# Self-attention written out without loops: transposes and outputs placed between projections, first keys and values computed in its tail, one clip pass done as a relu on the ScalarE

**Profiler page.** One profiled execution on the slowest core, in us unless ns is written; L12 is line 12 of the kernel. 1 busy time (PEld: TensorE's weight loads), 2 busy tenths in 40 slices (PEclk: granted clock), 3 DMA queues, 4 the chain that ended last, 5 costly groups with the idle time before them and its releaser, 6 DMA issues. The chain is left out here.

```text
span 1382.8 us, 14921 instructions
## 1 busy us (share of the span) xinstructions
PE 1186.1 (86%) x5274; PEld 597.7 (43%) x5306; DVE 857.6 (62%) x1075; ACT 624.0 (45%) x1048; POOL 757.6 (55%) x420
## 2 busy tenths in 40 slices
PE   6989797855889999999999999988848888888875
PEld 2434343322534454444544545433215455455443
DVE  0758587872746666665566666644176776777662
ACT  0243223221246555465554655445424655655643
POOL 1010010100088988888898888879524655655651
PEclk9999798977899999999999999999989999999997
DMA  9465153415130111102130020040020000000000
GB/s 336 140 263 186 28 195 111 167 46 120 38 96 24 35 47 44 53 24 47 36 96 24 23 57 19 20 145 1 1 66 0 9 16 16 8 17 16 16 12 20
DMA packets 43735, 90.52 MB, mean 65 GB/s; under 512 B 6328, under 2 KB 22588, under 8 KB 43088
## 3 DMA queue, kind: packets, MB, share of 16 engines
q1 hardware_dynamic: 33904, 53.88, 13.5%
q0 software_dynamic: 6048, 32.25, 6.4%
q10 hardware_dynamic: 3712, 3.48, 0.8%
HBM read 59.15 MB, written 12.47 MB: 52 GB/s over the span
## 5 line engine op out<-in xcount | busy, mean ns | idle before, releaser
L736 POOL TENSOR_TENSOR c_acc<-c_acc,c_probs 128x1024 f32<-128x1024 f32 x186 | 435.8, 2383 | 9.6 <-ACT c_probs L784 8.9
L963 DVE TENSOR_REDUCE c_mx<-c_ps_mx 128x1 f32<-128x1024 f32 x256 | 303.9, 1212 | 173.2 <-PE c_ps_mx L883 171.5
L784 ACT ACTIVATE c_probs<-c_ps_s 128x512 f32<-128x512 f32 x512 | 295.3, 599 | 249.6 <-PE c_ps_s L894 238.2
L894 PE MATMUL c_ps_s<-c_q,c_k 128*128 128x512 f32 x512 | 275.3, 559 | 27.1 <-ACT c_probs L784 13.6
L278 PE MATMUL a_ps_qkv<-a_w_qkv,a_xT 128*128 128x512 f32 x384 | 178.6, 627 | 15.1 <-DMA a_xT<-in_xT_t 7.9
L883 PE MATMUL c_ps_mx<-c_k,c_q 101*128 101x512 f32 x512 | 169.7, 413 | 11.2 <-DMA c_q<-c_q_lo 9.5
L894 PEld LDWEIGHTS c_ps_s<-c_q,c_k 128*128 128x128 f32 x512 | 94.9, 191 | 188.8 <-ACT c_probs L784 110.3
L736 POOL TENSOR_TENSOR c_acc<-c_probs 128x1024 f32<-128x1024 f32 x32 | 75.3, 2379 | 126.9 <-PE c_ps_job L851 68.4
L907 PE MATMUL c_ps_pv<-c_probs,c_v 128*32 128x512 f32 x1024 | 139.0, 615 | 0.9 <-ACT c_probs L784 0.9
L278 PEld LDWEIGHTS a_ps_qkv<-a_w_qkv,a_xT 128*128 128x128 f32 x384 | 77.1, 203 | 112.7 <-issue 95.9
L883 PEld LDWEIGHTS c_ps_mx<-c_k,c_q 101*128 101x128 f32 x512 | 97.3, 195 | 51.8 <-issue 17.8
(11 more groups left out here) (161 smaller groups left out, 1721.1 us busy)
## 6 DMA issues: line engine op xcount, KB each, us to landing
a_w_raw<-in_w_ffn POOLq DMA_DIRECT2D x32, 768.0 KB, 6.2
ctxT<-in_ctxT SPq DMA_DIRECT2D x4, 2048.0 KB, 9.3
c_q<-c_q_hi SPq DMA_DIRECT2D x128, 64.0 KB
w_quantized<-a_w_ints POOLq DMA_DIRECT2D x18, 384.0 KB, 2.8
c_k<-c_k_hi SPq DMA_DIRECT2D x32, 128.0 KB
c_q<-c_q_lo SPq DMA_DIRECT2D x64, 64.0 KB
out<-f_res SPq DMA_DIRECT2D x16, 256.0 KB, 2.0
a_w_qkv<-in_w_qkv SPq DMA_DIRECT2D x3, 1024.0 KB, 11.5
```

The source lines that it names most:

```text
L736: nc.gpsimd.tensor_tensor(to, old, pair_tile(n), ALU.add).then_inc(summed, 1)
L784: nc.scalar.activation(exp_tile(n), ps_s[n % 2][:], ACT.Exp).then_inc(exp_done, 1)
L894: nc.tensor.matmul(ps_s[n % 2][:], k[:, g, kt * P:(kt + 1) * P], q[:, g, j, :], start=True, stop=True).then_inc(s_done, 1)
L963: nc.vector.tensor_reduce(out=mx[:, i % 2, m:m + 1], in_=ps_mx[m % 2][:], axis=AX.X, op=ALU.max).then_inc(mx_taken, 1)
```

**Old kernel.**

| | before |
|---|---|
| median of 3 runs | 1384.57 us |
| profiled execution | 1384.62 us, span 1382.8 us |
| TensorE busy | 1186.1 us (86%) |
| VectorE busy | 857.6 us (62%) |
| ScalarE busy | 624.0 us (45%) |
| GpSimd busy | 757.6 us (55%) |

**Reference program.**

```python
def self_attn(query, ...):                 # query is (4, 512, 512), read as (L, N, E): it attends over the 4, not the 512
    q = split_heads(query @ q_proj.T + q_bias) * scale          # 16 heads of 32
    k = split_heads(query @ k_proj.T + k_bias)
    v = split_heads(query @ v_proj.T + v_bias)
    attn = softmax(where(causal, q @ k.T, -10000.0))
    return (attn @ v) @ out_proj.T + out_bias
def cross_attn(query, ctx, mask, ...):     # 16 query heads, 4 key/value heads, ALiBi slopes, keys masked
    return softmax(mask(Q @ K.T / sqrt(dh) + m * rel)) @ V @ Wo
def weight_quant(w):
    scale = 1.0 / clip(mean(abs(w)), EPS)
    return clip(round(w * scale), -1.0, 1.0) / scale
def ffn(x, w_gate, w_up, w_down):          # act_quant is 8-bit, per token
    h = silu(bitlinear(x, w_gate)) * bitlinear(x, w_up)
    return bitlinear(fwht(h), w_down)
x = layernorm(x + self_attn(x)); x = layernorm(x + cross_attn(x, ctx)); x = layernorm(x + ffn(x))
```

**Modification.** The loops over tiles 2 and 3 are written out, so that each tile can have its own order. TensorE transposes rows 0 to 2 of the tile before between the projections of rows 0 and 1, and row 3 after those of row 1; after the last tile it alternates transposes and outputs, computes the first keys (into projection banks), and at the end the first values. VectorE's row b waits only for transpose b of the tile before. The clip's subtraction and one of its bounds become a relu pass of ScalarE over the chunk (max(w - MAGIC + 1, 0)), and VectorE does min and a subtraction in one pass. The last two clips come after the last norm. The tile that holds the raw weight chunks is allocated outside the stage, and cross-attention keeps its split keys, values and split queries in it. Four copies of the first query go from ScalarE's DMA queue.

```diff
 # ScalarE
@@ round_weights
+                    act.wait_ge(w_biased, 3 * (W_PER_TURN * (i - 2) + n) + 3)
+                    nc.scalar.activation(w, w, ACT.Relu, bias=unmagic[:, 0:1]).then_inc(w_clipped, 1)
...
-            with act.Fori(2, NT) as i:
-                transposed(i - 1)
-                round_weights(i, (0, 1))
-                exps(i, 1)
-                stds(i - 1)
-                round_weights(i, (2, 3))
-                exps(i, 2)
-                round_weights(i, (4, 5))
-                exps(i, 3)
-                round_weights(i, (6, 7))
-            transposed(NT - 1)
+            for i in range(2, NT):
+                for b in range(3):
+                    transposed(i - 1, b)
+                round_weights(i, (0,))
+                transposed(i - 1, 3)
+                exps(i, 1)
+                round_weights(i, (1, 2))
+                stds(i - 1)
+                round_weights(i, (3,))
+                exps(i, 2)
+                round_weights(i, (4, 5))
+                if i < NT - 1:
+                    exps(i, 3)
+                    round_weights(i, (6, 7))
+            for b in range(3):
+                transposed(NT - 1, b)
+            exps(NT - 1, 3)
+            round_weights(NT - 1, (6,))
+            act.wait_ge(w_done, W_CHUNKS - 2)
+            for c in range(2):
+                act.wait_ge(kv_done, c + 1)
+                nc.scalar.activation(k_hi[:, c * S:(c + 1) * S], ps_qkv[c][:], ACT.Copy).then_inc(keys_high, 1)
+            transposed(NT - 1, 3)
+            round_weights(NT - 1, (7,))
             stds(NT - 1)
+            for c in range(2):
+                act.wait_ge(kv_done, c + 3)
+                nc.scalar.copy(v[:, 0, 4 * c:4 * c + 4, :], ps_o[c][:].rearrange("p (k c) -> p k c", k=4)).then_inc(kv_split, 1)
+            act.wait_ge(kv_split, 4)
 # TensorE
+            def first_keys():
+                pe.wait_ge(ahead_in, 16 * 6)
+                pe.wait_ge(qkv_taken, 3 * B * NT)
+                for c in range(2):
+                    for n in range(KT):
+                        last = nc.tensor.matmul(ps_qkv[c][:], ahead["wk"][:, n, :], ahead["ctxT"][:, n, c * S:(c + 1) * S],
+                                                start=n == 0, stop=n == KT - 1)
+                    last.then_inc(kv_done, 1)
+
+            def first_values():
+                for c in range(2):
+                    pe.wait_ge(out_taken, B * (NT - 1) + c + 1)
+                    for t in range(4):
+                        for n in range(KT):
+                            last = nc.tensor.matmul(ps_o[c][:, t * P:(t + 1) * P],
+                                                    ahead["ctxT"][:, n, (4 * c + t) * P:(4 * c + t + 1) * P], ahead["wv"][:, n, :],
+                                                    start=n == 0, stop=n == KT - 1)
+                    last.then_inc(kv_done, 1)
+
+            def tile(i):
+                project(i, 0)
+                for b in range(3):
+                    transpose(i - 1, b)
+                project(i, 1)
+                transpose(i - 1, 3)
                 for b in range(B):
+                    output(i - 1, b)
+                project(i, 2)
+                project(i, 3)
...
-            with pe.Fori(2, NT) as i:
-                project(i, 0)
-                transpose(i - 1)
-                project(i, 1)
-                output(i - 1)
-                project(i, 2)
-                project(i, 3)
-            transpose(NT - 1)
-            output(NT - 1)
+            for i in range(2, NT):
+                tile(i)
+            for b in range(3):
+                transpose(NT - 1, b)
+                output(NT - 1, b)
+            first_keys()
+            transpose(NT - 1, 3)
+            output(NT - 1, 3)
+            first_values()
 # VectorE
                 if not first:
-                    dve.wait_ge(t_done, B * i)
+                    dve.wait_ge(t_done, B * (i - 1) + b + 1)
...
-                    dve.wait_ge(w_biased, 3 * c + 3)
-                    nc.vector.tensor_scalar(w, w, MAGIC, 1.0, ALU.subtract, ALU.min).then_inc(w_clipped, 1)
...
-                    nc.vector.tensor_scalar(ints, w, -1.0, None, ALU.max).then_inc(w_done, 1)
+                    nc.vector.tensor_scalar(ints, w, 2.0, 1.0, ALU.min, ALU.subtract).then_inc(w_done, 1)
...
+            for b in range(3):
+                residual(NT - 1, b)
+            for c in range(2):
+                dve.wait_ge(keys_high, c + 1)
+                nc.vector.scalar_tensor_tensor(out=k_lo[:, c * S:(c + 1) * S], in0=ps_qkv[c][:], scalar=1.0,
+                                               in1=k_hi[:, c * S:(c + 1) * S].bitcast(F32), op0=ALU.mult,
+                                               op1=ALU.subtract).then_inc(kv_split, 1)
+            residual(NT - 1, 3)
+            scale(NT - 1)
+            clip_weights(NT - 1, (6, 7))
 # cross-attention
-FIRST = [("T", 0, t) for t in range(NT)] + [("K", 0, c) for c in range(2)] + [("Q", 0), ("Q", 1)] \
-    + [("V", 0, c) for c in range(2)] + [("ext", 0)]
+FIRST = [("T", 0, t) for t in range(NT)] + [("Q", 0), ("Q", 1)] + [("ext", 0)]
...
+                if job == ("Q", 0):
+                    finished(act, job)
+                    for j in range(HPG):
+                        act.dma_start(q[2 * DH:3 * DH, 0, j, :].bitcast(F32),
+                                      q_lo[DH * j:DH * j + DH, 0, :].bitcast(F32)).then_inc(stack_in[0], 16)
```

More of the change, by code:

```diff
@@ L42, with self_attention @@
 MASKED = -2.0 ** 100
-def self_attention(nc, A, x_sb, ahead, staged, w_mean, w_quantized, up_later):
+def self_attention(nc, A, x_sb, ahead, staged, w_mean, w_quantized, up_later, parts_later):
     with ExitStack() as ctx:
@@ L121, in self_attention, with out_bank @@
         w_done = sem("w_done")
+        kv_done = sem("kv_done")
+        keys_high = sem("keys_high")
+        kv_split = sem("kv_split")
         step = sem("step")
         NRING = len(ps_qkv)
+        def out_bank(i, b):
+            if i == NT - 1 and b >= 2:
+                return ps_qkv[b][:]
+            return ps_o[b % 2][:]
         block = ctx.enter_context(nc.Block())
@@ L203, in exps, with transposed @@
                 nc.scalar.activation(e[:, 0:b + 1, :], score[:, 0:b + 1, :], ACT.Exp, scale=SCALE).then_inc(exp_done, 1)
[L205 to L213, removed]
+            def transposed(i, b):
+                act.wait_ge(t_done, B * i + b + 1)
+                if i:
+                    act.wait_ge(out_done, B * i)
+                nc.scalar.copy(cxT[:, b], ps_t[:].rearrange("p (k t) -> p k t", k=KT)).then_inc(t_taken, 1)
             def stds(i):
@@ L243, in _ @@
             magnitudes(range(2, 4))
-            transposed(0, range(4, 8))
+            for b in range(B):
+                transposed(0, b)
+                magnitudes(range(4 + b, 5 + b))
             exps(1, 1)
@@ L283, in slot, with transpose @@
                 return ps_qkv[n % 4][:]
-            def transpose(i):
-                for b in range(B):
[L287 to L302, removed]
+            def transpose(i, b):
+                pe.wait_ge(ctx_ready, B * i + b + 1)
+                if i or b:
+                    pe.wait_ge(t_taken, B * i + b)
+                for k in range(KT):
+                    last = nc.tensor.transpose(ps_t[:, k * P:(k + 1) * P], cx[:, b, k * P:(k + 1) * P], ident[:])
+                last.then_inc(t_done, 1)
@@ new lines, in output @@
+            def output(i, b):
+                pe.wait_ge(t_taken, B * i + b + 1)
+                if i == NT - 1 and b >= 2:
+                    pe.wait_ge(qkv_taken, 3 * B * NT)
+                elif i or b >= 2:
+                    pe.wait_ge(out_taken, B * i + b - 1)
+                for k in range(KT):
+                    last = nc.tensor.matmul(out_bank(i, b), cxT[:, b, k, :], w_out[:, k, :],
+                                            start=k == 0, stop=k == KT - 1)
+                last.then_inc(out_done, 1)
@@ L307, in _ @@
             pe.wait_ge(w_out_in, 16)
[L308 to L313, removed]
+            tile(1)
             pe.wait_ge(small_set, 3)
@@ L331, in _ @@
             done = [0]
-            start = [0]
             def link(ins):
@@ L337, in link @@
                 ins.then_inc(step, 1)
-                dve.wait_ge(step, start[0] + done[0])
+                dve.wait_ge(step, done[0])
             def row(i, b, first=False):
@@ L374, in row, with residual, scale @@
                 dve.wait_ge(ctx_ready, B * i + b + 1)
-            def norm(i):
+            def residual(i, b):
                 dve.wait_ge(xn_in, 16 * i + 16)
[L378 to L383, removed]
+                dve.wait_ge(out_done, B * i + b + 1)
+                nc.vector.tensor_tensor(y[:, b, :], out_bank(i, b), xn[:, b, :], ALU.add).then_inc(out_taken, 1)
+                dve.wait_ge(out_taken, B * i + b + 1)
+                link(nc.vector.tensor_tensor(y[:, b, :], y[:, b, :], b_out[:], ALU.add))
```

(48 more changed lines are left out.)

26 lines of the change are left out of this document (13 added, 13 removed).

**Estimate beforehand.** The prediction saw VectorE and TensorE alternating over the first 345 us, neither full, each waiting for the other. Gains 8 + 15.4 - 5 + 4 + 7.7 + 2 = 32 us, less 3 for TensorE, gave 1355.5 us; range 1344 to 1368 us.

**After the run.** The kernel now needs 1.3% less time.

| | before | after |
|---|---|---|
| median | 1383.59 us (4 runs) | 1366.16 us (4 runs, 1363.12 to 1367.9) |
| profiled execution | 1384.62 us, span 1382.8 us | 1363.12 us, span 1361.3 us |
| TensorE busy | 1186.1 us (86%) | 1181.0 us (87%) |
| VectorE busy | 857.6 us (62%) | 843.2 us (62%) |
| ScalarE busy | 624.0 us (45%) | 649.0 us (48%) |

The ratio is 0.9871 (95% interval 0.9857 to 0.9884): 17.4 us less by the medians, where 28 to 29 us had been forecast. The profiled execution of after is its fastest, and 21.5 us under that of before.

What follows compares the result with a forecast made beforehand.

Steps and rivals of the forecast that it cites:

- Order of row 1: Tiles 2 and 3: with the last transpose behind row 1's projection, 12 us between takes becomes about 8, saving 8 us in both.
- the unlikely way to a slower kernel: ScalarE holds evictions behind roundings, so VectorE and TensorE wait out each added pass: 1388 us; chance of slower 0.04.
- The relu: Weight clips: moving the first pass of 16 chunks to ScalarE frees 15.4 us of VectorE, at an estimated 1.5 us a pass.
- 5 us given back: Weight clips: VectorE waits for ScalarE about 2 us for chunks 5 and 13 and a little elsewhere, 5 us deducted.
- The tiles together: First stage's tiles: row order, clip pass, waits for ScalarE and TensorE's limit sum as 8 + 15.4 - 5 - 3 = 15.4 us.
- the 3 us deducted for TensorE as the next limit: Tiles: TensorE needs nearly 58 us a tile and becomes the next limit, so 3 us come off the gains.
- Tail: After the last row: three outputs and the keys go beside it, last clips and store stand behind the norm; net 4 us.
- Start of cross-attention: Removing the first keys saves 7.7 us of TensorE ahead of the queries, and the path to the first maximum loses about 2.
- the four copies on the second queue: Start of cross-attention: sending four of the copies on the second queue shortens the path to the first maximum by about 2 us.

**Why the prediction was right in its direction and too large by 11 us.**

**Main cause.** The kernel got faster, 1366.16 us against 1383.59, because of the order of work in tiles 1 to 3: the last row's transpose taken out of the way of the projections of row 1, each row waiting only for its own transpose, and the weight chunks' rounding spread over ScalarE's gaps. With that order alone put back, and the relu, the written-out loops and the new tail kept, the kernel took 1383.66 us (ratio to before 0.9997, 0.9984 to 1.0009). Of the 17.5 us lost, 8.0 lay between the takes of rows 0 and 1 (VectorE's reading of their results out of PSUM) and 8.7 in the rest of tiles 2 and 3; the three parts of the order were not tried one by one. With the two passes of VectorE put back in the new order the kernel took 1372.22 us, so the relu is worth 6.1 us there, and without it the new order and tail are still 11.4 us under the median of before. In the old order the relu seems to cost more than it gives: VectorE waited for ScalarE 12.1 us at the clips and 5.2 us at the last exponential (4.5 and 2.2 in the new order), and the last row ended at 296.05 us, where it ended at 293.60 in the kernel before. This is read from traces; the old order without the relu but with the new tail was not run. The work moved out of cross-attention is worth about 2 us.

**Order of row 1: the step failed.** It was said that row 1's first result would be ready beforehand, and 12 us between the takes of rows 0 and 1 would become 8, in both tiles. In tile 2 the step held in size, 15.6 us where it had been 19.1. In tile 3 the 12 us became 15.4, so that the two tiles together gave nothing here. What was overlooked is that a transpose needs its predecessor evicted, and ScalarE does that in its own order, behind two chunks of rounding and relu: the second transpose waited 7.12 us. The trace of before showed 3.91 us of this wait already, at the same place. In tile 2 the evictions stood behind the wait for the weights' mean, and the second transpose waited 3.34 us. The Trainium skill (Perfetto Trace Analysis, "Tensor Engine Instruction (MATMUL, LD_WEIGHTS)") says that ScalarE, VectorE and GpSimd are strict FIFO. The trace agrees: the copy started at 205.58, right after the relu. With the evictions put ahead of the roundings the gap fell to 8.6 us and the kernel took 1355.92 us. With the relu undone and the evictions left where they were it was 10.0 us, so the relu caused most of the miss. The wait also cost clock: TensorE's first projection of row 1 ran at a granted clock of 0.64 after it and at 1.00, in 3.60 us, with the evictions first. That ScalarE holds evictions behind roundings had been named, but only as the unlikely way to a slower kernel; it belonged in the likely case, as a cost.

**Order elsewhere: not forecast.** Tile 1, which has no clips, ended 4.6 us sooner, since there the projection of row 1 did come earlier (its last result was taken at 85.39 instead of 89.87). The forecast had given tile 1 nothing. Each row also stopped waiting for all four transposes. Row 0 of tile 2 had waited 3.90 us for them before, but VectorE then waited another 5.34 us for row 1's first result, so no run shows that this wait had cost anything by itself.

**The relu: right mechanism, size off.** 15.4 us less 5 us given back were counted; 6.1 us arrived. One relu took 1.57 us on ScalarE, near the 1.5 estimated, and the wait at the second chunk after row 2 of tile 3 was 2.05 us, as estimated (2). What was missing is that it holds evictions 3.2 us longer (the second transpose of tile 3 waited 7.12 us with it, 3.91 us without), and that VectorE waits 2.2 us for the last exponential. The Trainium skill (ScalarE: Activation LUTs, "Rules for kernel authors") advises VectorE for a relu, and gives about 0.3 us and 0.83 ns per element for an ACTIVATE; an estimate from its figures is 1.57 us for 1536 elements, and the trace agrees. Its advice does not decide here: the pass it replaced took 0.96 us on VectorE, and the longer one on ScalarE still left the kernel 6.1 us faster.

**The tiles together** gave 15.1 us, where 8 + 15.4 - 5 - 3 = 15.4 had been forecast. That is a match of the sum, by terms that missed in opposite directions, and no merit of the forecast. No run shows the 3 us deducted for TensorE as the next limit: with the evictions put first, the time from row 0's take in tile 3 to the end of its last row fell further, from 71.6 to 66.5 us.

**Tail: the step failed, 0.8 us in place of 4.** That the last clips and their store would hold the end of the stage was said, but what follows the clips was given no price. There are two such parts: the store's landing, and GpSimd's drain of 4.15 us, which in the kernel before ran beside the outputs (300.7 to 304.9). The last clips end at 295.0, the drain runs from 298.5 to 302.7, and the next stage begins at 303.2. With the clips ahead of the norm the stretch from the last row to the next stage's first matmul was 17.7 us in place of 25.05 and the kernel took 1360.29 us. Against the 25.87 us of before, the new tail without the late store was thus 8.1 us shorter, and the late store took 7.3 of them back. The Trainium skill (DMA: Bandwidth & Descriptors, "Anatomy of one DMA — SWDGE (gpsimd) path") gives 2.0 us and the bytes over 436 GB/s; an estimate from its figures is 2.9 us for a store of 384 KB, and the trace has 2.9 us from issue to landing for the last two.

**Start of cross-attention: the step failed, 3.7 us in place of 9.7.** The keys' 7.7 us were taken for time on the path. What set the path was the DMA queue: the copies of keys and queries went out only after the waits for the extra rows and the stored mask, 13 us after the stage began (316.20), and before the change that wait had ended unseen while the keys were computed. So the queries' copies began 15.0 us after the stage's first matmul, where it had been 16.1: the missing keys gave 1.1 us. The other 2.5 us came from the four copies on the second queue, ScalarE's, forecast at about 2: the sync queue issued its eight in 4.9 us, where twelve had taken 7.5. With the copies put ahead of those waits the first maximum came 18.1 us after the stage's first matmul in place of 21.4.

The query's projection also ran slower, 5.71 us in place of 3.60, at a granted clock of 0.65 from 308 to 314, where with the keys back ahead of it the clock was 1.00 from 312 to 320. So the keys had also covered TensorE's rise from 1.2 GHz after the change of stages. But this did not cost the change its gain: with the last clips ahead of the norm the clock never fell, the projection took 3.67 us, and the first maximum still came 21.5 us after the first matmul. It can count only once the copies no longer wait for the mask.

The tail and the start of cross-attention together fell 3.2 + 6.0 = 9.2 us short, most of the 10.7 us between the 1355.5 us forecast and the 1366.16 us measured. The rest is no more than the scatter between executions, 1363.12 to 1367.9 us for the change alone, and is put down to nothing.

**What to carry to other kernels.**

When an engine is freed by moving work to another that works in order, look first at what stands behind the moved work in that other engine's order: short evictions that release the busiest engine belong ahead of long passes that nobody waits for. Where a stage ends on all engines, the last store's landing and GpSimd's drain can be what it ends with, as here; give GpSimd its last work early. Work removed from the head of a stage is worth only what the next wait there leaves over; read the DMA queue's own timeline before counting it.

**What the runs showed of the hardware that had not been expected.**

- GpSimd's drain at the end of the first stage took 4149 ns in all eight kernels, before and after among them; a store as the last work of a stage here cost its landing (2.9 us) and this drain.
- The first transposes of the new stage ran at a granted clock of 0.50 (1.2 GHz) before, after, and with the keys put back, after 7 to 17 us in which TensorE had idled. With the last clips ahead of the norm it had idled for 2.23 us, and the granted clock was 1.00. What comes next pays for the rise: the keys' first projection 4.74 us where the second took 3.60, or, without keys, the query's 5.71 us. Within a stage it was the same: after the transpose's 7.12 us of waiting in tile 3 the clock was 0.50, with waits of 0.77 us in its place 1.00.
- The feed-forward and cross-attention stages from the first score on, the same work in all kernels, took between 1009.1 and 1014.3 us from one profiled execution to another. Differences of 2 to 3 us between kernels had therefore to be read from landmarks ahead of that point.
